# VectorE's compares for placed receivers, moved from one sub-step to the other

### What is the reference?

```python
edge_in = concat([edges, nodes[receivers], nodes[senders]], -1)
new_edges = relu(edge_in @ We1 + be1) @ We2 + be2
agg = segment_sum(new_edges, receivers, N)
new_nodes = relu(concat([agg, nodes], -1) @ Wn1 + bn1) @ Wn2 + bn2
out = layernorm(x + new_nodes)
```

### What does the change do?

Among VectorE's instructions the three compares that make `pick` for a pair are no longer issued in sub-step s = 0 of that pair, ahead of the subtraction of low parts, but in sub-step s = 1 of the pair before, at the same place in the sub-step. For the first such pair they stand ahead of the loop. The subtraction stays where it was.

```diff
                 dve.wait_ge(placed, 2)
                 dve.wait_ge(spotted, 1)
+                make_picks(EARLY)
 
                 def step(i):
                     for s in range(2):
...
                             make_onehots(h + 1, s, i - 2)
                             make_low(h + 1, s, i - 2)
                         if s == 0 and has_edges(i):
-                            make_picks(i)
                             make_receivers_low(i)
+                        if s == 1 and has_edges(i + 1):
+                            make_picks(i + 1)
                         if has_half(i, s, -1):
                             norm_nodes(h - 1, s, i - 3)
```

### What does the profiler show before the change?

The page is one execution under the profiler, slowest core; times in us unless marked ns, Lnnn a source line. Parts: engine busy times, 40 slices in busy tenths (PEclk is TensorE's granted clock), DMA queues, the critical chain, the costliest instruction groups (busy, mean ns, idle before and its releaser), DMA issues.

```text
span 1045.8 us, 28546 instructions
## 1 busy us (share of the span) xinstructions
PE 945.0 (90%) x7066; PEld 755.5 (72%) x7066; DVE 825.2 (79%) x2883; ACT 529.1 (51%) x1029; POOL 705.7 (67%) x613
## 2 busy tenths in 40 slices
PE   1477999999999999999999999999999999999986
PEld 0265777777777777777777777777777777777764
DVE  8613888888878888888878888878888888878887
ACT  0013555555546555555546555546556555555543
POOL 7876777677757766776776776776677777766400
PEclk9787999999989999999999999999999999999999
DMA  3125667667657667667667667657667667657642
GB/s 67 26 64 132 147 152 177 164 148 180 160 128 184 156 149 184 157 156 175 164 147 171 159 155 174 164 144 175 160 150 178 164 151 177 165 138 178 150 107 77
DMA packets 306259, 155.70 MB, mean 149 GB/s; under 512 B 209033, under 2 KB 290437, under 8 KB 306233
## 3 DMA queue, kind: packets, MB, share of 16 engines
q1 hardware_dynamic: 175855, 84.19, 33.1%
q10 hardware_dynamic: 111306, 51.63, 17.3%
q0 software_dynamic: 19072, 19.57, 11.8%
HBM read 116.31 MB, written 38.95 MB: 148 GB/s over the span
## 4 chain that ended last, share of the span: by engine, by line
PE 85%; issue 6%; DVE 3%; DMA 2%; ACT 1%; SPq 1%; POOL 1%; ACTq 0%; DVEq 0%
PE ps_new L751 16%; PE ps_nh L743 16%; PE ps_node L784 8%; PE ps_node L737 8%; PE ps_msg L728 8%; PE ps_s L684 7%; PE ps_eh L712 5%; PE ps_eh L715 4%; PE ps_eh L701 4%; PE ps_eh L702 4%; PE ps_er L693 2%; PE ps_er L672 2%; PE ps_s L674 1%; PE ps_node L636 1%; DMA xwin<-in_x 1%
## 5 line engine op out<-in xcount | busy, mean ns | idle before, releaser
L568 POOL DMA_INDIRECT edge_recv<-in_x,gather_ids x204 | 212.4, 1041 | 148.0 <-PE ps_s L674 95.5
L572 POOL DMA_INDIRECT sender<-in_x,gather_ids x204 | 266.3, 1305 | 64.1 <-issue 57.1
L577 POOL DMA_INDIRECT edge_recv<-in_x,gather_ids x188 | 224.8, 1196 | 65.0 <-issue 64.7
L751 PEld LDWEIGHTS ps_new<-wn_sb,nhid 128*128 128x128 f32 x1568 | 200.8, 194 | 50.3 <-ACT nhid L945 27.8
L743 PE MATMUL ps_nh<-node_t,wn_sb 128*128 128x512 f32 x392 | 209.9, 619 | 0.0
L751 PE MATMUL ps_new<-wn_sb,nhid 128*128 128x64 f32 x1568 | 199.6, 272 | 1.6 <-ACT nhid L945 1.6
L939 ACT ACTIVATE node_t<-ps_node 128x512 f32<-128x512 f32 x196 | 117.1, 597 | 106.5 <-PE ps_node L784 106.4
L945 ACT ACTIVATE nhid<-ps_nh,bn_c 128x512 f32<-128x512 f32 x196 | 133.1, 682 | 69.8 <-PE ps_nh L743 69.8
L1216 DVE TENSOR_TENSOR y<-ps_new,xt 128x512 f32<-128x512 f32 x98 | 67.8, 692 | 104.5 <-PE ps_new L751 103.4
L728 PEld LDWEIGHTS ps_msg<-we_sb,ehid 128*128 128x128 f32 x784 | 103.3, 193 | 51.3 <-issue 44.5
L784 PE MATMUL ps_node<-onehot,windows_hi 128*64 128x128 f32 x784 | 132.0, 245 | 0.0
(11 more groups left out here) (105 smaller groups left out, 1375.1 us busy)
## 6 DMA issues: line engine op xcount, KB each, us to landing
windows<-messages SPq DMA_DIRECT2D x784, 33.0 KB
xt<-in_x SPq DMA_DIRECT2D x97, 256.0 KB
out<-res ACTq DMA_DIRECT2D x97, 256.0 KB
xwin<-in_x SPq DMA_DIRECT2D x188, 96.0 KB
edge_recv<-in_edge_attr ACTq DMA_DIRECT2D x97, 128.0 KB
messages<-rec ACTq DMA_DIRECT2D x94, 132.0 KB
rel_b<-rels SPq DMA_DIRECT2D x47, 256.0 KB
edge_recv<-in_x,gather_ids POOLq DMA_INDIRECT x392
```

Source lines behind the costliest of these rows:

```text
L568: pool.indirect_dma_start(out=edge_recv[:, s, u, D:2 * D], out_offset=None, in_=x, in_offset=bass.IndirectOffsetOnAxis(ap=gather_ids[:, s, ...
L572: pool.indirect_dma_start(out=sender[:, s, u * D:(u + 1) * D], out_offset=None, in_=x, in_offset=bass.IndirectOffsetOnAxis(ap=gather_ids[: ...
L577: pool.indirect_dma_start(out=edge_recv[:, s, u, D:2 * D], out_offset=None, in_=x, in_offset=bass.IndirectOffsetOnAxis(ap=gather_ids[:, s, ...
L751: mm = pe.matmul(ps_new[:, (w * U + u) * D:(w * U + u + 1) * D], nhid[:, w, u * P:(u + 1) * P], wn2_sb[:, :], start=True, stop=True)
```

### How fast was the old version?

| | |
|---|---|
| time, median of 3 runs | 1045.33 us (1045.15 to 1047.2) |
| the profiled execution | 1047.68 us, span 1045.8 us |
| busy: TensorE, VectorE | 945.0 us (90%), 825.2 us (79%) |
| busy: ScalarE, GpSimd | 529.1 us (51%), 705.7 us (67%) |
| mean granted TensorE clock | 0.973 |
| chain that ended last | TensorE 85%, issue 6%, VectorE 3%, DMA 2% |
| loads of `rel_b` (256 KB each) | 47 |

### What was expected?

TensorE, 90% busy, was taken to set the order, idling 0.79 us a pair before the pick matmuls. The kernel before, 1046 us, plus 47 x 1.15 = 54 us gave the forecast of 1098 us, range 1038 to 1148.

### Faster or slower?

The kernel now needs 10.1% more time.

The changed kernel takes 1157.84 us (median of 4 runs, 1147.54 to 1166.5) against 1046.26 us for the kernel before: ratio 1.1015, 95% interval 1.096 to 1.107. It is 112 us slower. The ratio is taken over the executions in the chip's fast state alone, which leaves out the one of 1166.5 us, so that it lies a little under 1157.84 / 1046.26. The profiled execution has a span of 1159.4 us, 113.6 us more than before, and a mean granted TensorE clock of 0.896 instead of 0.973.

A forecast was written before the change was run, and what follows sets the result against it.

The forecast's parts named there:

- The landing of the row: At VectorE's compares: rel_b, issued at 509.71 behind four window loads, lands near 513.2, so VectorE stands about 2.2 us.
- What the idle time pays: Before VectorE's sums: its idle 1.04 us pays part of the stall; about 1.15 us a pair remains, 54 us more.
- The way to TensorE: From VectorE's compares, the unpaid delay arrives at the sums, the subtraction and so TensorE's pick matmuls, about 1.15 us each pair.
- The clock: On TensorE: longer waits may make slow stretches (eight matmuls in 1.80 us, not 1.00) more common; only widens the range upwards.
- The better side: At the compares: rel_b lands by 511.3, no new wait arises, 37 us less, 1008 us; chance of faster 0.16.

### Why the direction was right and the size half of what was measured

**The main cause.** Moving the compares ahead made them ask for the broadcast row `rel_b` before it had landed. VectorE stood 2.25 us at them in a pair, that is, in one step of the loop over two groups of edges (101.4 us in 45 pairs). Part of that reached TensorE. In the pair shown its waiting grew from 0.79 us, ahead of the matmuls that pick rows from the windows, to 0.99 us ahead of the matmuls `ps_new` and 0.29 us ahead of the pick matmuls, and behind these waits it ran at a granted clock of 0.61 for about 8 us; over the run its same 7066 matmuls took 1041.9 us instead of 945.0. The 112 us are about half stall and half clock: with TensorE's wait filled by useless transposes the changed kernel took 1102.58 us instead of 1157.84, 55 us less, and a pair of the changed kernel that kept a clock of 1.00 takes 20.6 us instead of 19.4, some 58 us in 47 pairs. With the row issued at the head of SyncE's sub-step, 12.9 us ahead of its compares, and all else as changed, the kernel took 992.49 us: 5% faster than the kernel before instead of 10% slower.

**The landing of the row: right in kind, a little early.** The prediction took the row to land 3.5 us after its issue and the stall to be about 2.2 us. It took 4.16 us in the pair shown. The stall was 2.25 us on average, but 2.65 us in a pair that kept its clock; behind slow matmuls VectorE comes to the compares later, so the average hides the later landing. The reading behind it was that the four window loads `xwin`, ahead of the row in the queue, reached ScalarE barely in time. It carried: with the row issued just ahead of those loads instead of behind them, it took 5.2 us, the windows came late in its place (ScalarE waited 71.4 us for them), and the kernel took 1054.91 us. The Trainium skill (DMA: Bandwidth & Descriptors, section "Queues, rings and completion order") says that each DMA engine takes the descriptors of a ring in their order. That agrees with the windows becoming late when the row went ahead of them; why the row itself then took 1 us longer it does not tell, and no run here shows it.

**What the idle time pays: the sum right, its terms less so.** The prediction let VectorE's idle 1.04 us before the sums pay for a part of the stall and passed on about 1.15 us a pair, 54 us in all (1045 and 54 are 1099; it wrote 1098). The idle time did go to zero in the trace, and 1.2 us a pair was passed on; with TensorE's wait filled, at a clock of 0.982, the changed kernel took 1102.58 us, 58 us over the kernel before. That the two agree so well is in part luck: the stall with the clock kept is 0.45 us longer than was predicted, and some 0.35 us more of it than the 1.04 was paid, between those sums and the subtraction, which without the compares lie 5.27 us apart in such a pair and 5.62 us in the kernel before.

**The way to TensorE: incomplete.** The prediction had the delay arrive through the sums and the subtraction only. It also came through ScalarE: its square root (`std`) waits for VectorE's statistics, and the relu (`nhid`) that TensorE needs stands behind it in ScalarE's order. This did not change the size much. With the relu put ahead of the root the wait moved to the pick matmuls (67.3 us), and the kernel took 1141.73 us.

**The clock: the step that failed.** The prediction saw the same eight matmuls take 1.00 us in one pair and 1.80 us in another, said that longer waits might make that common, and then left it out of the sum, as a widening of the range. It is a term as large as the other: 1157.84 us against 1102.58 us with the wait filled, 55 us. In the kernel before, three compares more on VectorE (56 us of work) cost 182 us, and with the wait ahead of the pick matmuls filled 54 us. So the sum is 1046 + about 57 for the stall + about 55 for the clock.

The trace of the kernel before held a sign of it. The slow eight matmuls at 543.72 stand behind a longer wait than those of 1.00 us (0.79 us in the pair shown at first):

```profile
541.60 1.53 PE L684 MATMUL ps_s<-pick,xparts 128*128 128x128 f32 x12 [1.09 <-issue]
```

Four of its pairs, behind the first, take 21.0 to 22.6 us instead of 19.4, two of them behind the longest waits, 1.09 and 1.18 us; the other two stand behind 0.84 and 0.93 us, about as long as other pairs stood without loss. Had all 47 pairs become as slow, that would have been 75 to 150 us (an estimate from these pairs); the prediction's range left 50 for it.

The Trainium skill (TensorE: Matmul & The Clock Gate, section "A second HAM failure mode: psum-queue depth-cycling") tells of a kernel in which short idle times between groups of matmuls made the clock go back and forth, so that its throughput fell although its median matmul ran at the full clock. The runs here agree in that (what caused it there, the use of PSUM banks, no run here shows): the clock was 0.896, with 96.9 us more busy time for 16.7 us more idle time, and the median of the matmuls `ps_new` stayed at 275 ns while their mean rose from 272 to 296.

**The better side: right in kind, too small.** The prediction gave 1008 us, 37 us less, if the row came in time. It was 992.49 us. TensorE's idle time fell by 38.7 us, about the wait that the prediction counted; its busy time fell as well, from 945.0 to 931.0 us. The four slow pairs of the kernel before, with some 8 us more of busy time in all, went, and without a wait in it a pair's matmuls are busy for 18.37 us instead of 18.56.

### What carries over to other kernels?

Before an instruction is moved ahead in an engine's strict order, ask when its input is issued, not only when its output is wanted; the transfer has to move ahead with it, and here the two together were worth 5% where either alone was worth nothing or less. Where TensorE is the busy engine, price a longer wait by its own length and by the matmuls behind it at the lower clock: compare the duration of the same matmuls behind short and long waits in the trace, and put the difference into the sum. In this kernel the length of a wait did not tell which pairs would lose the clock, so that the slow pairs that the trace already has give only a bound. Busy time that grows while the number of instructions stays the same is the sign of it, and filling the wait with useless matmuls is a quick test. How much longer the busy time is, is not yet the price: here 96.9 us of it were worth 55.

### What did the runs show of the hardware?

That so short a wait costs the clock was not expected: with 0.40 us more VectorE work a pair, TensorE's wait ahead of the pick matmuls became 1.18 us instead of 0.79, and the time went from about 1048 to 1158 us. With the wait at 1.99 us the granted clock was 0.56 in the 7.7 us behind it and 0.877 over the run; with the same time filled by transposes it was 0.980 over the run.

The length of one wait does not decide it alone. With three compares more, nearly every pair stood behind a wait of 1.98 us; most of them took 23.8 us, but seven near the end kept a clock of 1.00 and took 20.6. With one compare more, equal waits of 1.18 us were followed by pairs of 21.35 and 23.0 us in turn, at clocks of 0.92 and 0.85. In the changed kernel a pair behind a wait of 1.44 us kept 1.00, and one behind 0.99 us had 0.85. And with the row issued just ahead of the windows TensorE stood 1.08 us a pair (50.7 us in 47), up to 1.6 us, ahead of other matmuls, and its clock stayed at 0.990 over the run. What makes the difference stays open; it was not tried.
